# Rotated token order, late middle tiles, and a first expert mixture as accumulated products on an eight-core hybrid block

### What is the reference?

```python
# differential attention: 8 heads, 2 maps each, head dimension 8, causal
x = x + attn_a(layernorm(x))
#   attn = softmax(scores + causal mask); w = attn[map 0] - lam * attn[map 1]
#   o = w @ v;  o = o * rsqrt(mean(o*o) + eps) * (1 - LAMBDA_INIT);  o @ Wo.T
# mixture of 8 experts, one chosen for each token
x = x + ffn(layernorm(x))
#   probs = softmax(xt @ router_w + router_b); gate = max(probs); idx = argmax(probs)
#   y = gate * (xt @ expert_w[idx] + expert_b[idx])
# causal linear attention (2 heads, 128 features), then layernorm and a feed-forward of 512
x = x + attn_b(layernorm(x))
x = x + ffn(layernorm(x))     # the same mixture again
```

### Which lines change?

Each core's tokens are rotated on the host, so that its own two tiles stand last; keys that would then be in the future get a large negative score through a further row of the operands, and the picking by multiplications goes. Attention has twelve steps: 4 head pairs for the query tiles 0 to 3, then for 6 and 7, then for 4 and 5; six tiles go on to the mixture after eight steps and two after all twelve. The causal masks of both score products are added on TensorE by a product of the identity with a mask of 128 x 128, and GpSimd's selection on the exponentials goes. In the first mixture GpSimd builds, for each tile, 8 diagonal matrices of the gates; TensorE multiplies the tokens by them, ScalarE and VectorE copy half of the result each, and TensorE sums the 8 expert products and the bias product in one PSUM bank. Each engine has an order string of its own. The order of the linear attention becomes pair 3, queries, pairs 1, 2, 0, and most of the filler matmuls of this part go. The loads of the query operands of the second half move from the SP queue to ACT's. The second mixture computes as before.

```diff
--- before
+++ after
-ISSUE = (
-    "AAAAAAAAATAAAA",
-    "BABABABABTBAAAPA",
...
-    "BPABPBAABPABAPBABAPBAABPBHBTBDBPB",
-    "BPBPBPBPPBWBPBNPBHBPBPBXBBPBRCPPPH")
...
+STEPS = [(0, 0, 4), (1, 0, 4), (2, 0, 4), (3, 0, 4),
+         (0, 6, 8), (1, 6, 8), (2, 6, 8), (3, 6, 8),
+         (0, 4, 6), (1, 4, 6), (2, 4, 6), (3, 4, 6)]
+OUTS = [(k,) for k in range(len(STEPS))]
+SLOT = (2, 3, 4, 5, 0, 1, 6, 7)
+FIRST_TILES, LAST_TILES = (2, 8), (0, 2)
+MOE_TILES = (6, 7, 2, 3, 4, 5, 0, 1)
+LA_ORDER = (3, None, 1, 2, 0)
...
+PE_ORDER = (
+    "AAAAAAAAATAAAAABABABPBTABAABABAPBAPTPBABAABPABPPTPABABABHBAPBHAPBAPBABPTABABABHABAPBPPPABAAABTPP",
+    "BAABAPBHBAPPBABAPABBAPPAHPBAPTBPPBAABPABABBPAPPBTPHAPBPABPABABABPBPAPPBPTHBAPABPABPABPABPABAPBBT",
+    "APBABHPABAPBABABAPPBDTPPPABPWBBBHPABPAPBBPTBXBPHPRBPPPPBPBPHBBePBgePPPHeeyeedewyeyxetkeerfeyfyye",
+    "etkgfeyeytksfzsszqtkfqassass")
+DVE_ORDER = (
+    "AAAAAAAAATAAAAAAATAAAAAATAAAATAAAHASHAAATAAASHAAAAAASTAAAHASAAAAAHATAAAAATHAAAASAASTHAAASAAAATAA",
+    "HASAAAADTAWHAANTSXHRSCHgSeHeyLewyvnmeueryoeyocvymugeyovemuyyovmuoaa")
+ACT_ORDER = (
+    "BBBBBBBBOBBBBOBBBBBBBBBBOBBBBOBBBBBBBBBOBBBBBBBOBBBBBBBOBBBBBBBBBBOBBBBBOBBBBBBBBBOBBOCBBBBBeOee",
+    "dexetkfecfetketkfftqkqf")
+POOL_ORDER = (
+    "TTTTHZTHHZTHTZHTZTHHZZTHZTZWHTHZZGGHGZHGGwvGGvfGvffvffff",)
...
-BUSY_LATER, BUSY_T, BUSY_LATER_X = 13, 3, 2
-BUSY_P = (4, 2, 5, 1, 0, 2, 2, 0)
...
+                sp.dma_start(Kop[CLEAR_ROW:P:HALF, n, :, :].bitcast(fp32),
+                             pick_d[:, TB + n * (W5 // 2):TB + (n + 1) * (W5 // 2)].rearrange("o (h c) -> o h c", h=1
+                                                                       ).broadcast_to([2, HEADS, W5 // 2])).then_inc(s_keys, 16)
...
-            link(pool.memset(tri_rows[:, :, :], 0.0))
-            link(pool.memset(tri_keys[:, :, :], 0.0))
-            for r in (0, HALF):
...
+            for masks, sign in ((future_keys, 1), (past_queries, -1)):
+                link(pool.memset(masks[:, :], 0.0))
+                pool.affine_select(out=masks[:, :], in_=masks[:, :], compare_op=ALU.is_ge, fill=MASKED, base=0,
+                                   pattern=[[-sign, P]], channel_multiplier=sign).then_inc(s_oz, 1)
...
-            def mask(row):
-                _, kt, _ = ROWS[row]
-                q0 = P * (kt % GT)
-                pool.wait_ge(s_exp, 2 * items_to(row))
-                diag = E[:, row % ESLOTS, :, q0:q0 + P]
-                pool.affine_select(out=diag, in_=diag, compare_op=ALU.is_ge, fill=0.0, base=0,
-                                   pattern=[[0, 2 * PAIR], [1, P]], channel_multiplier=-1).then_inc(s_mask, 1)
...
+            def diagonals(n):
+                t = MOE_TILES[n]
+                pool.wait_ge(ffn[0]["w"], 1 if t >= FIRST_TILES[0] else 2)
+                if n >= RING:
+                    pool.wait_ge(s_xd, 2 * (n - RING) + 2)
+                pool.affine_select(out=DG[n % RING], in_=WG[:, t, :].rearrange("p (e o) -> p e o", o=1).broadcast_to([P, NE, P]),
+                                   compare_op=ALU.is_equal, fill=0.0, base=0,
+                                   pattern=[[0, NE], [-1, P]], channel_multiplier=1).then_inc(s_dg, 1)
...
+            def store_first_experts(n):
+                act.wait_ge(s_xd, 2 * n + 1)
+                if n >= RING:
+                    act.wait_ge(s_y, n - RING + 1)
+                act.copy(XS[:, n % RING, 0:EH, :].rearrange("p e q -> p (e q)"), ps[:, XD_BANKS[0], :]
+                         ).then_inc(s_xa, 1)
...
-                def weigh(n):
-                    g, j = n // gt, n % gt
-                    act.wait_ge(f["w"], g + 1)
-                    if n >= RING:
-                        act.wait_ge(f["sum"], n - RING + 1)
-                    for e in range(de, NE):
-                        if e % EH == 0:
-                            act.wait_ge(f["e"], 2 * n + e // EH + 1)
-                        b = 2 * (n % RING) + e // EH
-                        last = act.activation(EO[:, n % RING, e, :], ps[:, b, e % EH * D:(e % EH + 1) * D], ACT.Copy,
-                                              scale=WG[:, g, j, e:e + 1])
-                        if e % EH == EH - 1:
-                            last.then_inc(f["m"], 1)
...
-                    for k in range(2 * diag):
+                    if diag:
                         for h in range(2):
-                            r = slice(HALF * h, HALF * (h + 1))
-                            at = (j + 1) * width - P + HALF * k
-                            last = pe.matmul(ps[:, first + h, at:at + HALF], tri_rows[r, k, :], tri_keys[r, k, :],
-                                             start=False, stop=k == 1)
+                            at = (j + 1) * width - P
+                            last = pe.matmul(ps[:, first + h, at:at + P], identb[:, :], future_keys[:, :],
+                                             start=False, stop=True)
                 last.then_inc(s_a, 1)
...
+                    for h in range(2 * diagonal(row)):
+                        last = pe.matmul(ps[:, banks[h], j * width:j * width + P], identb[:, :], past_queries[:, :],
+                                         start=False, stop=True)
...
+            def sort_tokens(m):
+                n, b = divmod(m, 2)
+                pe.wait_ge(s_dg, n + 1)
+                if m == 0:
+                    pe.wait_ge(s_ring, len(RING_AT))
+                if n:
+                    pe.wait_ge((s_xa, s_xv)[b], n)
+                pe.matmul(ps[:, XD_BANKS[b], :], FXN[:, MOE_TILES[n], :],
+                          DG[n % RING][:, b * EH:(b + 1) * EH, :].rearrange("p e q -> p (e q)"), start=True, stop=True
+                          ).then_inc(s_xd, 1)
...
+            def sum_experts(n):
+                t = MOE_TILES[n]
+                g = int(t < FIRST_TILES[0])
+                rows = len(GROUP_TILES[g]) * NE
+                to = ps[:, MOE_BANKS[n % 2], 0:D]
+                if n == 0:
+                    pe.wait_ge(s_w2, 16 * 13)
+                    pe.wait_ge(s_ebs, 16 * FG)
+                if n >= len(MOE_BANKS):
+                    pe.wait_ge(ffn[0]["x"], n - len(MOE_BANKS) + 1)
+                pe.wait_ge(s_wte, g + 1)
+                pe.matmul(to, WT[0:rows, g, :], EB[0:rows, t - GROUP_TILES[g][0], :], start=True, stop=False)
                 for b in range(2):
-                    pe.matmul(ps[:, first + b, :], ones3[:, :], eb[:, b * W5:(b + 1) * W5], start=True, stop=False)
-                    pe.matmul(ps[:, first + b, :], FXT[:, t * P:(t + 1) * P],
+                    pe.wait_ge((s_xa, s_xv)[b], n + 1)
+                    for e in range(b * EH, (b + 1) * EH):
+                        last = pe.matmul(to, XS[:, n % RING, e, :], ew[:, e, :], start=False, stop=e == NE - 1)
+                last.then_inc(s_y, 1)
...
-            def pick_own():
-                dve.wait_ge(s_x1, 1)
-                mine = X[:, OWN0:TB, :]
-                fence(dve.scalar_tensor_tensor(out=mine, in0=mine, scalar=own[:, 3:4], in1=PK, op0=ALU.mult, op1=ALU.add))
-                fence(dve.scalar_tensor_tensor(out=mine, in0=X[:, 2 * OWN:3 * OWN, :], scalar=own[:, 2:3], in1=mine,
-                                               op0=ALU.mult, op1=ALU.add))
...
-                def combine(n):
-                    g, j, t = n // gt, n % gt, t0 + n
-                    eo = EO[:, n % RING, :, :]
-                    dve.wait_ge(f["m"], (NE - de) // EH * (n + 1))
-                    dve.tensor_reduce(ES[:, n % RING, :], eo.rearrange("p e d -> p d e"), AX.X, ALU.add).then_inc(f["sum"], 1)
-                    dve.wait_ge(f["sum"], n + 1)
-                    dve.tensor_tensor(X[:, t, :], ES[:, n % RING, :], X[:, t, :], ALU.add).then_inc(f["x"], 1)
...
+            def store_later_experts(n):
+                dve.wait_ge(s_xd, 2 * n + 2)
+                if n >= RING:
+                    dve.wait_ge(s_y, n - RING + 1)
+                dve.tensor_copy(XS[:, n % RING, EH:NE, :].rearrange("p e q -> p (e q)"), ps[:, XD_BANKS[1], :]
+                                ).then_inc(s_xv, 1)
+            def add_experts(n):
+                t = MOE_TILES[n]
+                dve.wait_ge(s_y, n + 1)
+                dve.tensor_tensor(X[:, t, :], ps[:, MOE_BANKS[n % 2], 0:D], X[:, t, :], ALU.add
+                                  ).then_inc(ffn[0]["x"], 1)
...
+        later = OWN0 - OWN * quarter
+        weights = _np.zeros((1, TB + S // 2 + W5 // 2), _np.float32)
+        weights[0, [SLOT[t] for t in range(later, TB)]] = 1.0
+        weights.view(_np.uint32)[0, TB:TB + later * P // 2] = TWO_MASKED
+        weights.view(_np.uint32)[0, TB + S // 2:] = TWO_ONE_BITS
...
```

More of the change, by code:

```diff
@@ L118, with half_of, tiles_in, columns_of @@
 AX = mybir.AxisListType
-STEPS = [(pair, half) for half in (1, 0) for pair in range(NPAIR)]
-LAST = len(STEPS) - 1
-STEP_TILES = {0: range(GT, TB), 1: range(GT)}
+LAST = len(OUTS) - 1
+OUT_OF = {s: k for k, steps in enumerate(OUTS) for s in steps}
+def half_of(s):
```

(85 more changed lines are left out.)

1023 lines of the change are left out of this document (494 added, 529 removed).

### What does the profiler show before the change?

How to read it: one execution, slowest core, us unless ns; L and a number is a source line. 1 busy time by engine, 2 the same in 40 slices (tenths; PEclk the granted TensorE clock), 3 DMA queues, 4 the chain that set the end, 5 groups by cost and what they waited for, 6 DMA issues and landing times.

```text
span 227.1 us, 4185 instructions; the slowest of 8 cores (222.8 to 227.1 us)
## 1 busy us (share of the span) xinstructions
PE 188.6 (83%) x1502; PEld 92.7 (41%) x1510; DVE 165.5 (73%) x327; ACT 129.7 (57%) x317; POOL 86.2 (38%) x198
## 2 busy tenths in 40 slices
PE   7673877776989889988999799898889989977880
PEld 7542323322334332232433233444355467864530
DVE  4786878985998999999998216267998993343366
ACT  5156003653667588799798888757419846512140
POOL 7789173813356621661631632641301222001100
PEclk9999558796999999999999999999999999999997
DMA  5739322011000000000000000000000000000000
GB/s 128 158 128 229 93 83 73 12 40 28 1 2 3 2 3 0 5 0 0 6 1 3 2 0 3 1 3 0 1 0 0 0 0 3 0 1 3 0 0 23
DMA packets 8340, 5.91 MB, mean 26 GB/s; under 512 B 2488, under 2 KB 7744, under 8 KB 8320
## 3 DMA queue, kind: packets, MB, share of 16 engines
q1 hardware_dynamic: 7120, 4.53, 7.7%
q0 software_dynamic: 672, 0.86, 1.5%
q10 hardware_dynamic: 528, 0.26, 0.5%
HBM read 2.27 MB, written 0.13 MB: 11 GB/s over the span
## 4 chain that ended last, share of the span: by engine, by line
PE 48%; DVE 30%; POOL 7%; issue 5%; ACT 4%; DMA 3%; POOLq 0%; DVEq 0%; ACTq 0%
DVE NP L1286 12%; PE ps L941 11%; DVE NM L1286 7%; PE ps L921 6%; PE ps L894 5%; PE ps L1019 5%; DVE arena L1456 3%; PE ps L965 3%; PE ps L958 3%; ACT E L720 2%; PE ps L1084 2%; DMA X<-x 2%; DMA Qop<-arena 2%; PE ps L844 2%; DVE st L1225 2%
## 5 line engine op out<-in xcount | busy, mean ns | idle before, releaser
L720 ACT ACTIVATE E<-ps 128x512 f32<-128x512 f32 (+2 forms) x160 | 80.0, 554 | 42.7 <-PE ps L921 40.6
L1286 DVE TENSOR_REDUCE NP<-ps 128x2 f32<-128x1024 f32 (+3 forms) x56 | 61.0, 1142 | 3.9 <-PE ps L894 2.8
L894 PE MATMUL ps<-Kop,Qop 64*128 64x512 bf16 (+3 forms) x192 | 32.5, 358 | 11.8 <-DMA Qop<-arena 3.5
L941 PE MATMUL ps<-E,Vu 128*32 128x512 f32 (+3 forms) x384 | 41.5, 511 | 0.1
L921 PE MATMUL ps<-Qop,Kop 64*128 64x512 bf16 (+3 forms) x192 | 29.8, 334 | 5.1 <-ACT E L720 4.2
L1286 DVE TENSOR_REDUCE NM<-ps 128x2 f32<-128x1024 f32 (+3 forms) x24 | 24.1, 1044 | 6.2 <-PE ps L901 6.1
L575 POOL TENSOR_SCALAR_AFFINE_SELECT E<-E 128x512 f32<-128x512 f32 x32 | 20.3, 638 | 21.1 <-ACT E L720 20.4
L801 ACT ACTIVATE arena<-ps,WG 128x128 f32<-128x128 f32 x72 | 19.8, 384 | 6.3 <-PE ps L1019 3.3
L894 PEld LDWEIGHTS ps<-Kop,Qop 64*128 64x128 bf16 x192 | 9.7, 96 | 27.7 <-DVE NP L1286 11.6
L502 POOL TENSOR_SCALAR ve<-mv 128x2 f32<-128x2 f32 (+1 forms) x10 | 2.0, 196 | 49.5 <-DVE mv L1228 49.4
L921 PEld LDWEIGHTS ps<-Qop,Kop 64*128 64x128 bf16 x192 | 8.3, 94 | 29.6 <-ACT E L720 27.0
(11 more groups left out here) (170 smaller groups left out, 260.8 us busy)
## 6 DMA issues: line engine op xcount, KB each, us to landing
Kop<-arena SPq DMA_DIRECT2D x12, 96.0 KB, 2.9
Qop<-arena POOLq DMA_DIRECT2D x6, 96.0 KB, 3.7
Qop<-arena SPq DMA_DIRECT2D x6, 96.0 KB, 2.3
w<-b_w SPq DMA_DIRECT2D x2, 256.0 KB, 3.7
ew<-f_ew SPq DMA_DIRECT2D x1, 512.0 KB, 7.4
Kop<-arena SPq DMA_DIRECT2D x12, 32.0 KB, 3.6
X<-x SPq DMA_DIRECT2D x1, 256.0 KB, 4.0
X<-x ACTq DMA_DIRECT2D x1, 256.0 KB, 4.7
```

The source lines that it names most:

```text
L720: act.activation(dst, src.rearrange("p (x q) -> p x q", x=len(heads)), ACT.Exp, scale=SCORE_SCALE).then_inc(s_exp, 1)
L894: last = pe.matmul(ps[:, first + h, j * width:(j + 1) * width], Qop[r, i // GT, PAIR * pair + x, i % GT * P:(i % GT + 1) * P], Kop[r, k0 / ...
L941: last = pe.matmul(ps[col:col + 32, PV_BANK, W5 - width:W5], Vu[:, PAIR * STEPS[s][0] + x, kt, :], E[:, row % ESLOTS, 2 * x + h, W5 - widt ...
L1286: dve.tensor_reduce(to[:, :, heads[0]:heads[-1] + 1, i % GT], ps[:, first:first + 2, 0:len(heads) * (k1 - k0)].rearrange("p h (x w) -> p h ...
```

### What were the times without the change?

| | |
|---|---|
| time, median of 3 | 230.91 us (228.56 to 231.89) |
| span of the profiled core (0) | 227.1 us; the 8 cores 222.8 to 227.1 us |
| TensorE (PE) busy | 188.6 us (83%), 1502 matmuls |
| VectorE (DVE) busy | 165.5 us (73%) |
| ScalarE (ACT) busy | 129.7 us (57%) |
| GpSimd (POOL) busy | 86.2 us (38%) |
| chain of waits that ended last, by engine | PE 48%, DVE 30%, POOL 7%, issue 5%, ACT 4%, DMA 3% |
| granted TensorE clock, mean | 0.948 on the profiled core |

### Did it help?

Slower: a run takes 20.5% more time than it did.

The change makes the kernel a fifth slower: 276.41 us (275.58 to 278.31) against 230.25 us (228.56 to 231.89) for the kernel before on the same chip, a ratio of 1.205 with a 95% interval of 1.195 to 1.215. The profiled core has a span of 275.0 us, before 227.1 us.

The account below looks back on a forecast made before the run. TensorE was taken to bound the kernel: 9 to 11 us more work, against 6 to 7 us of idle time recovered, 1.5 us at the start and 0.5 us at the end; 231.5 us expected, 8 times in 10 between 224 and 239 us.

Parts of the forecast that it names:

- Its own balance: Whole kernel: TensorE's extra work against recovered idle time and an earlier start leaves it 1 to 2 us slower, within 2%.
- the masks are about even on TensorE: Attention: masks of the first scores get cheaper, those of the second are new, about even on TensorE.
- Idle time that was to be recovered: Attention and behind it: separate orders, no GpSimd mask wait and a lighter first mixture recover 6 to 7 us of TensorE idle.
- The mixture: First mixture: 4.1 us instead of 2.44 per tile, 13.5 us more for eight; dropped fillers give back up to 7 us.
- The start: Start of the kernel: a shorter set-up of the masks is worth about 1.5 us.
- The end: From 199 us on: stays as it is; the own tiles' causal products leave the end of the chain, 0.5 us.

### Why was the prediction wrong?

The prediction was 231.5 us, within 2% of before, with a range of 224 to 239 us. The kernel took 276.4 us. The forecast knew that TensorE bounds the kernel and that the change gives it more work; it mis-sized that work by a factor of four (9 to 11 us forecast; 42.5 us more busy time in the whole kernel, 231.1 against 188.6 us). Its own balance of 1 to 2 us slower than 230.9 us would have been 232 to 233 us, not 231.5 us, which changes nothing in the outcome.

**The step that failed: "the masks are about even on TensorE".** Before, the causal mask of the first scores was put on by four products of 64 columns for each head, each in one 64-row half of the array, like the score products around them; the mask of the second scores was a selection by GpSimd. The change puts both on by identity products over all 128 rows. These look cheap: a pair has 256 columns to stream, as four small ones have. But each pair stands between score products of 64 rows, and every change of tile shape holds TensorE up for 0.10 us: a pair of score products of 512 columns holds it for 0.32 us when another shape follows and for 0.23 us when its own follows, in the trace before as in the one after. And without a change of shape behind it an identity pair still takes 0.12 us, where four small products, two in each half of the array, take 0.06 us. Together that is 2 * 0.10 + 0.06 = 0.26 us for each masked block. The mask lines alone are busy for 39.2 us (20.6 and 18.6 us) instead of 14.7 us, and the score products beside them are busy for longer too. In the attention the shape changes 368 times instead of 143 times, and TensorE's busy time went from 113.2 to 149.2 us (by some 34 us on cores with the same granted clock, 0.90).

This is the largest single cause, and runs in both directions show it. With the masks of the changed kernel put on by 64-row products, twice as many of them, TensorE was busy in the attention for 118.6 us instead of 149.2 us (25 us less on cores at like clocks), and the kernel took 257 us instead of 276.4 us. With identity masks for the first scores alone put into the old kernel, half as many mask products as it had, TensorE was busy for 124.6 us instead of 113.2 us, and cores at like clocks took 5 to 8 us longer. With no masks at all on TensorE the changed kernel took 256.1 us at a lower clock than the one with 64-row masks; on cores at like clocks the attention was 3 to 5 us shorter than with them. So of the 46 us, some 19 are the shape of the mask products, some 3 to 6 us more are masks in any shape, and some 21 us are not masks at all and lie in the rest of the attention, the mixture and the start.

The Trainium skill states the rule behind the first term in TensorEngine Tiling (Array Packing), Key Properties under Tiling Modes: "Mode switching requires drain". The trace agrees: 0.32 us instead of 0.23 us for the same pair of score products when the shape changes behind it. The Trainium skill's same list in TensorEngine Tiling (Array Packing) says that different tiles can work in parallel. The trace agrees with that too: four small products are done in 0.06 us though one alone has a duration of 0.19 us.

Nearly all of the price stood in the trace before, in the 0.32 and 0.23 us. With 64 masked blocks of the first scores and 64 of the second at 0.26 us each, the mask term alone would have been an estimate of 33 us of TensorE time, and the forecast far more than 2% slower.

**Idle time that was to be recovered.** The forecast took 6 to 7 us of TensorE's idle time back, by separate orders and without the wait for GpSimd's mask. That gain did not come. Idle time in the attention was 16.0 us before and 15.1 us after; with 64-row masks, once the stalls were gone, it was 24.0 us. There the second scores wait 11.8 us for ScalarE's exponentials, before 4.2 us. In the old order the output products of one row, of 512 columns and 1.0 us together, stood between most pairs of second-score items and covered the exponentials; in the new one first scores often stand there alone, and the output products of a row of 256 columns take 0.57 us. Moving thirteen of these output items into such gaps brought the attention from 142.6 to 139.8 us, and the whole kernel from 257.0 to 255.4 us. This in-order waiting and about 5 us of further work (narrow rows, the new second masks; 118.6 against 113.2 us) make up the 13.4 us by which the attention stays above the old 129.2 us. The split of these 13.4 us beyond the 2.8 us is argued from the waits, and not shown by a run.

**The mixture: right in mechanism, a little short in size.** The forecast had 13.5 us more for TensorE (its own terms, 4.1 against 2.44 us for each of eight tiles, give 13.3 us) and 7 us of fillers gone. In the trace the products of the eight tiles take 16.1 us for experts and 4.8 us for biases before, together 20.9 us, and 36.1 us after (15.8 us with the gate diagonals, 16.4 us experts, 3.9 us biases), 15.2 us more; the fillers, 8.0 us in this stretch before and 0.4 us after, gave back 7.6 us. TensorE's busy time behind the attention rose by 7.4 us and the stretch by 9.4 us, from 48.1 to 57.5 us: the idle time that was to shrink grew from 3.7 to 5.7 us. Here too the relieved engines, ScalarE from 28.7 to 16.3 us and VectorE from 36.8 to 26.5 us, were not the ones that the stretch waited for. These figures are read from the two traces; no run took the new mixture out.

**The start: wrong way.** 1.5 us were to be saved by a shorter set-up of the masks. On the profiled core the first score group started 4.0 us later, at 25.4 us, behind key operands whose load took 6.3 us; in the median of the eight cores it was 3.1 us. The new rows for future keys stood in front of most of the weights on the SP queue, with a wait for cleared operands, and the query operands of the second half had moved to ScalarE's queue. With the old order of these loads on top of the 64-row masks the first score group started 1.8 us earlier in the median, and the kernel took about 2 us less. The rest of the later start was not taken apart.

**The end: as forecast.** The last stretch was to stay as it was, and the own tiles' causal products to leave it, for 0.5 us. It went from 28.3 to 27.8 us; no run shows that it was those products.

### What carries over to other kernels?

Before a matmul is put between others, compare its tile shape (rows and columns of the array) with theirs: a product that is small by its columns can cost several times its streaming if it changes the shape twice, 0.10 us for each change here. Read that price from the trace, as the distance from start to start of the same product in front of its own shape and in front of another. Masks, biases and other additions into PSUM are worth writing in the shape of the products that they follow, even with more instructions. Where an engine is already busy for nine tenths, price each kind of instruction that is added from the trace, with its neighbours, by the distance from start to start, and give no credit for idle time until the order of the waits shows who fills it. Before two kernels are compared by a few us on their slowest cores, look at the granted clock of these cores: here a difference of 0.89 to 0.94 in one stretch hid most of what the last masks cost.

### What was not expected of the hardware?

Twice as many mask products in 64-row halves were cheaper by 30.6 us of busy time (some 25 us at like clocks) than half as many over 128 rows, and four of them fit into 0.06 us. A change of the tile shape cost 0.10 us at every width of the products in front of it, from 128 to 512 columns. In the profile's busy times a part of such stalls is booked on the neighbours: the second-score products of the same columns went from 29.8 to 35.0 us and came back to 31.8 us with 64-row masks, so the lines of the masks alone would have shown 24.5 us of the 36 us.
